# A graph network kernel: puts three groups behind their fetch, an early first message fetch, nodes one step behind the edges

**Profiler page.** One profiled execution on the slowest core, in us unless ns is written; L12 is line 12 of the kernel. 1 busy time (PEld: TensorE's weight loads), 2 busy tenths in 40 slices (PEclk: granted clock), 3 DMA queues, 4 the chain that ended last, 5 costly groups with the idle time before them and its releaser, 6 DMA issues.

```text
span 1866.3 us, 26601 instructions
## 1 busy us (share of the span) xinstructions
PE 1288.2 (69%) x7942; PEld 987.5 (53%) x7942; DVE 1254.8 (67%) x4534; ACT 846.0 (45%) x1831; POOL 1352.6 (72%) x1216
## 2 busy tenths in 40 slices
PE   4777766565556555489898998898898989882000
PEld 3454434344344433367777777777776777771000
DVE  6887864344334433468877777777877778777995
ACT  1121112122111211146665656565666656564999
POOL 7777756777777777777787877878787877854442
PEclk9877877877777877789999999999999999996555
DMA  8999977977776787456656666666666666654885
GB/s 244 303 287 281 287 182 182 241 180 191 178 190 178 179 185 187 112 136 160 151 144 148 146 153 140 152 150 152 153 143 149 145 147 150 160 129 120 276 276 186
DMA packets 323282, 338.47 MB, mean 181 GB/s; under 512 B 159851, under 2 KB 279237, under 8 KB 323141
## 3 DMA queue, kind: packets, MB, share of 16 engines
q1 hardware_dynamic: 257285, 249.61, 45.1%
q0 software_dynamic: 65856, 87.18, 25.3%
HBM read 209.30 MB, written 146.56 MB: 191 GB/s over the span
## 4 chain that ended last, share of the span: by engine, by line
POOL 24%; ACT 9%; issue 9%; DMA 7%; PE 5%; DVE 4%; SPq 1%; ACTq 0%; POOLq 0%; DVEq 0%
POOL arena L527 14%; POOL sum_table L602 10%; ACT arena L747 7%; DMA arena<-node_table 4%; PE bank L1179 3%; DMA arena<-node_table,dst_t 2%; PE bank L1144 1%; DVE arena L953 1%; DVE arena L878 1%; ACT L697 1%; PE bank L1161 1%; PE bank L1140 0%; DVE arena L906 0%; DVE arena L901 0%; ACT arena L694 0%
## 5 line engine op out<-in xcount | busy, mean ns | idle before, releaser
L527 POOL DMA_INDIRECT arena<-m_table,ptr x392 | 379.1, 967 | 132.0 <-issue 116.4
L602 POOL DMA_INDIRECT sum_table<-arena,put_sum x196 | 317.2, 1619 | 77.4 <-issue 56.4
L527 POOL DMA_INDIRECT arena<-node_table,dst_t x196 | 205.7, 1050 | 64.6 <-issue 60.2
L574 POOL DMA_INDIRECT node_table<-arena x196 | 192.4, 982 | 73.1 <-issue 57.0
L845 DVE TENSOR_TENSOR arena<-bank,arena 96x512 f32<-96x512 f32 x49 | 33.6, 687 | 295.8 <-ACT arena L640 295.8
L527 POOL DMA_INDIRECT kept_x<-x,arena x196 | 186.8, 953 | 59.6 <-issue 59.6
L659 ACT ACTIVATE arena<-bank 96x512 f32<-96x512 f32 (+1 forms) x294 | 151.5, 532 | 148.4 <-PE bank L1144 146.0
L1098 PE MATMUL bank<-ident,arena 128*96 128x128 f32 x392 | 78.5, 365 | 197.8 <-DMA arena<-m_table,ptr 197.7
L1144 PEld LDWEIGHTS bank<-ident,arena 128*96 128x96 f32 x1176 | 153.8, 175 | 108.3 <-issue 63.4
L640 ACT ACTIVATE arena<-bank 96x512 f32<-96x512 f32 x49 | 29.1, 594 | 395.9 <-PE bank L1098 395.9
L1098 PEld LDWEIGHTS bank<-ident,arena 128*96 128x96 f32 x392 | 65.4, 225 | 238.9 <-DMA arena<-m_table,ptr 235.5
(11 more groups left out here) (139 smaller groups left out, 3098.4 us busy)
## 6 DMA issues: line engine op xcount, KB each, us to landing
arena<-node_table SPq DMA_DIRECT2D x98, 576.0 KB, 5.7
node_table<-arena SPq DMA_DIRECT2D x49, 768.0 KB
sum_table<-arena SPq DMA_DIRECT2D x51, 400.0 KB
arena<-sum_table SPq DMA_DIRECT2D x48, 400.0 KB, 3.7
arena<-x_columns SPq DMA_DIRECT2D x98, 192.0 KB
node_table<-x SPq DMA_DIRECT2D x48, 384.0 KB, 5.9
out<-arena SPq DMA_DIRECT2D x46, 384.0 KB, 3.3
arena<-src_line SPq DMA_DIRECT2D x98, 128.0 KB, 3.7
```

The source lines that it names most:

```text
L527: return pool.indirect_dma_start(out=into, out_offset=None, in_=table, in_offset=bass.IndirectOffsetOnAxis(ap=idx, axis=0)).then_inc(done, 16)
L574: pool.indirect_dma_start(out=node_table, in_=m12[:, b % 3, j, :], in_offset=None, out_offset=bass.IndirectOffsetOnAxis(ap=put_agg[:, t:t ...
L602: pool.indirect_dma_start(out=sum_table, in_=sums[:, b % 3, j, :], in_offset=None, out_offset=bass.IndirectOffsetOnAxis(ap=put_sum[:, t:t ...
```

**Old kernel.**

| what | us |
|---|---|
| time before, median of 3 runs (1859.39 to 1869.14) | 1862.32 |
| the profiled execution's own time | 1868.05 |
| its span in the trace | 1866.3 |
| whole span: TensorE, VectorE, ScalarE, GpSimd busy | 1288.2, 1254.8, 846.0, 1352.6 |
| 420 to 780 us (layer 2): TensorE, VectorE, ScalarE, GpSimd busy | 197.3, 147.1, 66.7, 268.2 |
| the same: GpSimd idle between transfers without a releaser | 43.4 + 41.2 = 84.6 |
| 830 to 1650 us (attention): TensorE, VectorE, ScalarE, GpSimd busy | 743.9, 640.7, 507.4, 655.5 |
| the same: GpSimd idle between transfers without a releaser | 108.5 + 52.7 = 161.2 |

**Task.**

```python
def _egnn_conv(x, src, dst, edge_attr, W_msg, W_edge, W_root, b):
    msg = x[src] @ W_msg + edge_attr @ W_edge
    agg = jax.ops.segment_max(msg, dst, num_segments=x.shape[0])
    agg = jnp.where(jnp.isneginf(agg), 0.0, agg)
    return agg + x @ W_root + b
...
c1 = leaky_relu(_egnn_conv(X, src, dst, edge_attr, W1_msg, W1_edge, W1_root, b1))
c2 = leaky_relu(_egnn_conv(c1, src, dst, edge_attr, W2_msg, W2_edge, W2_root, b2))
x = _layernorm(x + c2)
...
q, k, v = x[src] @ qW, x[dst] @ kW, x[dst] @ vW          # 4 heads of 24
exp_s = exp(clip(sum(q * k, per head), -10, 10))
w = exp_s / (segment_sum(exp_s, src)[src] + 1e-8)
out = _layernorm(x + (x + segment_sum(w * v, src)))
```

**Modification.** The puts of layer 2 stand three groups behind their fetch instead of two, with four buffers `m12` instead of three. The message fetch of the attention stage's first group is issued before the wait for the puts, into a buffer at the arena's end. The nodes are one step behind the edges instead of two. In the step after the last edges are fetched, the last group's attention and its sums stand in another order against the node work: the products of the first node unit and the last join come after the attention's products, on ScalarE and VectorE alike.

```diff
-    LAG = 2
+    LAG = 1
+    BEHIND = 3
...
-        m12 = carve(3, TG, 2 * D)
+        m12 = carve(BEHIND + 1, TG, 2 * D)
...
-        m2_got = carve(2, TG, D)
+        m2_got = arena[:, ARENA - 2 * TG * D:ARENA].rearrange("p (a b c) -> p a b c", b=TG, c=D)
...
-            for g in range(G + 2):
+            for g in range(G + BEHIND):
                 if g < G:
                     wait(pool, c_root_done, g - 2)
...
-                b = g - 2
+                b = g - BEHIND
...
+            def fetch_m2(s):
+                for j in range(TG):
+                    t = s * TG + j
+                    fetch(m2_got[:, s % 2, j, :], m2_table, ptr[:, t:t + 1], e_m2_got[s % 2])
             wait_all(pool, c_stored, 16)
+            fetch_m2(0)
             wait_all(pool, c_put, PUT)
...
-                    wait(pool, e_src_added, s - 1)
-                    for j in range(TG):
-                        t = s * TG + j
-                        fetch(m2_got[:, s % 2, j, :], m2_table, ptr[:, t:t + 1], e_m2_got[s % 2])
+                    if s > 0:
+                        wait(pool, e_src_added, s - 1)
+                        fetch_m2(s)
...
# ScalarE; TensorE has the same with root() and join() in place of slope_c1() and take_sums()
-                if n1 is not None:
+                if n1 is not None and s < G:
                     slope_c1(k_node[n1])
-                if 0 <= joined < G:
+                if 0 <= joined < G - 1:
+                    take_sums(joined)
...
                     nc.scalar.activation(vals[:, :, D:DV], clipped[:], ACT.Exp).then_inc(e_exp_made, 1)
+                if s == G:
+                    slope_c1(k_node[n1])
+                    take_sums(G - 1)
                 if n1 is not None:
                     slope_c2(k_node[n1])
...
# VectorE
-                if n1 is not None:
+                if n1 is not None and s < G:
                     leaky_c1(k_node[n1])
...
                     made.then_inc(e_val_made, 1)
+                if n1 is not None and s >= G:
+                    leaky_c1(k_node[n1])
+                    unit_sum(k_node[n1], x1_of(n1))
+                    dve.wait_ge(u_pre_made, k_node[n1] + 1)
+                    measured = measure(x1_of(n1), moments[:, w], TG, TG)
+                    measured.then_inc(l_measured, 1)
```

More of the change, by code:

```diff
@@ L164, in gnn_program @@
         c1T = carve(2, GE)
-        m12 = carve(3, TG, 2 * D)
         matched = carve(TG, GE, dt=BF16)
-        carve = carver(arena, ARENA)
+        m12 = carve(BEHIND + 1, TG, 2 * D)
+        in_use = first_free + 3 * TG * D + 2 * GE + TG * GE // 2 + (BEHIND + 1) * TG * 2 * D
+        carve = carver(arena, ARENA - 2 * TG * D)
         raw_nodes = [carve(TG, NODE) for _ in range(RAW_NODES)]
@@ L192, in gnn_program @@
         both_rstd = carve(2, TG)
+        m2_got = arena[:, ARENA - 2 * TG * D:ARENA].rearrange("p (a b c) -> p a b c", b=TG, c=D)
+        assert in_use <= ARENA - 2 * TG * D
         carve = carver(arena, ARENA)
@@ L302, in gnn_program @@
         c_rows_made = sem("c_rows_made")
-        c_stored = ring("c_stored", 3)
-        c_put = ring("c_put", 3)
+        c_stored = ring("c_stored", BEHIND + 1)
+        c_put = ring("c_put", BEHIND + 1)
         c_counted = sem("c_counted")
@@ L468, in _ @@
                     wait(sp, c_rows_made, b + 1)
-                    sp.dma_start(edge_rows(m2_table, b), m12[:, b % 3, :, D:2 * D]).then_inc(c_stored[b % 3], 16)
+                    sp.dma_start(edge_rows(m2_table, b), m12[:, b % (BEHIND + 1), :, D:2 * D]).then_inc(c_stored[b % (BEHIND + 1)], 16)
             wait_all(sp, c_put, PUT)
@@ L574, in _ @@
                         pool.indirect_dma_start(
-                            out=node_table, in_=m12[:, b % 3, j, :], in_offset=None,
+                            out=node_table, in_=m12[:, b % (BEHIND + 1), j, :], in_offset=None,
                             out_offset=bass.IndirectOffsetOnAxis(ap=put_agg[:, t:t + 1], axis=0),
-                        ).then_inc(c_put[b % 3], 16)
+                        ).then_inc(c_put[b % (BEHIND + 1)], 16)
+            def fetch_m2(s):
+                for j in range(TG):
+                    t = s * TG + j
+                    fetch(m2_got[:, s % 2, j, :], m2_table, ptr[:, t:t + 1], e_m2_got[s % 2])
             wait_all(pool, c_stored, 16)
+            fetch_m2(0)
             wait_all(pool, c_put, PUT)
@@ L646, in _ @@
                     wait(act, c_back_done, b + 1)
-                    nc.scalar.copy(m12[:, b % 3, :, D:2 * D], bank[5 + 2 * (b % 2)][:, 0:TG * D].rearrange(
+                    nc.scalar.copy(m12[:, b % (BEHIND + 1), :, D:2 * D], bank[5 + 2 * (b % 2)][:, 0:TG * D].rearrange(
                         "p (j d) -> p j d", d=D)).then_inc(c_rows_made, 1)
                 if 0 <= g < G:
-                    wait(act, *turn(c_put, g - 3, PUT))
-                    wait(act, *turn(c_stored, g - 3, 16))
-                    nc.scalar.copy(m12[:, g % 3, :, 0:D], group_c(g)).then_inc(c_m1_copied, 1)
+                    wait(act, *turn(c_put, g - BEHIND - 1, PUT))
+                    wait(act, *turn(c_stored, g - BEHIND - 1, 16))
+                    nc.scalar.copy(m12[:, g % (BEHIND + 1), :, 0:D], group_c(g)).then_inc(c_m1_copied, 1)
             wait_all(act, c_put, PUT)
@@ L668, in slope_c2, with take_sums @@
                 slope(raw_of(k)[:, :, 0:D], bank[2 + k % 2][:, 0:TG * D].rearrange("p (r d) -> p r d", d=D), u_c2_sloped)
+            def take_sums(b):
+                wait(act, e_joined, b + 1)
+                wait(act, *turn(e_put, b - 3, PUT))
+                nc.scalar.copy(rows_of(sums[:, b % 3]), bank[7][:, 0:TG * DV]).then_inc(e_sums_made, 1)
             def normalize(t, n, at):
@@ L684, in _ @@
                     nc.scalar.copy(unit_xT[0:D, k % 2, :], bank[4][0:D, :]).then_inc(e_dxT_made, 1)
-                if n1 is not None:
+                if n1 is not None and s < G:
                     slope_c1(k_node[n1])
-                if 0 <= joined < G:
-                    wait(act, e_joined, joined + 1)
-                    wait(act, *turn(e_put, joined - 3, PUT))
-                    nc.scalar.copy(rows_of(sums[:, joined % 3]), bank[7][:, 0:TG * DV]).then_inc(e_sums_made, 1)
+                if 0 <= joined < G - 1:
+                    take_sums(joined)
                 if 0 <= b < G:
@@ L975, in _ @@
                     measured = measure(x1_of(n1), moments[:, w], TG, TG)
-                    if s >= G:
-                        measured.then_inc(l_measured, 1)
                 if 0 <= b < G:
@@ L1157, in second, with join @@
                 done.then_inc(u_c2_done, 1)
+            def join(b):
+                wait(pe, e_val_made, b + 1)
+                wait(pe, e_same_made, b + 1)
+                wait(pe, e_sums_made, b)
+                for r in range(TG):
+                    for a in range(r, TG):
+                        at = a * (a + 1) // 2 * P + r * P
+                        done = nc.tensor.matmul(bank[7][:, r * DV:(r + 1) * DV], same[:, at:at + P], vals[:, a, :],
+                                                start=(a == r), stop=(a == TG - 1))
+                done.then_inc(e_joined, 1)
             def turned(rows):
@@ L1169, in _ @@
                     turned(raw_ends[s % 2][:, :, 2 * D:NODE]).then_inc(e_dxT_done, 1)
-                if n1 is not None:
+                if n1 is not None and s < G:
                     root(k_node[n1])
[L1172 to L1181, removed]
+                if 0 <= joined < G - 1:
+                    join(joined)
                 if 0 <= b < G:
@@ L1201, in _ @@
                     done.then_inc(e_kv_done, 1)
+                if s == G:
+                    root(k_node[n1])
+                    join(G - 1)
                 if n1 is not None:
```

**Forecast.** GpSimd was taken to set the pace in the layer-2 and attention stages. The terms 10 + 1 - 2.5 + 5 = 13.5 us, taken off 1862.32 us, gave 1849 us, range 1838 to 1862.

**Effect.** New time over old: 0.992, so faster.

The changed kernel takes 1849.02 us (median of 7 runs, 1845.52 to 1857.49) against 1865.59 us (7 runs, 1856.65 to 1872.08) for the kernel before: ratio 0.992, 95% interval 0.9891 to 0.9949.

The account below looks back on a forecast made before the run.

Parts of the forecast that it names:

- Layer 2: Layer-2 stage: puts three groups behind fill GpSimd's waits of 8.0 and 7.8 us; gain 8 to 13 us, taken as 10.
- The early message fetch: Between the stages: fills GpSimd's 2.30 us standstill, puts the first node fetch back about 3 us; gain 0 to 2, taken 1.
- Nodes one step earlier at the head: Attention stage's start: first sums come about 5 us later, GpSimd has about 3 us to spare; loss 2 to 3 us.
- The middle: Attention stage between its head and tail: the forecast's sum holds no gain or loss for it.
- The feared half microsecond a step: Attention stage: earlier nodes make TensorE late for GpSimd, 0.5 us in each of 49 steps; about 1880 us, slower given 0.06.
- The end: Attention stage's tail: attention ahead of nodes saves about 3.5 us of waits, the dropped step 1 to 3; taken as 5 us.
- The final stage: Last stage of the kernel: stays at about 168 us.

Follow-up runs that it names:

- the nodes' part alone: The changed kernel with layer 2's puts two groups behind again and the first message fetch back behind the wait for the puts: 1856.33 us, ratio 0.9955 to the kernel before.

**Why the prediction was right, and which terms missed.**

The main cause of the outcome is the layer-2 stage. GpSimd sets its pace and in the profiled execution had 15.8 us of waits for put rows there; with the puts three groups behind their fetch the waits are gone, and the stage takes 498.3 us instead of 511.7. That part alone, in the kernel before, took 1855.13 us against 1863.87. The second cause is the end of the attention stage. The rest of the change alone took 1856.33 us, and the whole change with the old order at that end 1852.37 us. The two gains, 8.7 and 7.5 us, make up the whole of 15 to 17 us. That the forecast of 1849 us met the measured 1849.02 us to the decimal is luck. The forecast gain was 13.5 us; it was taken from a median of 1862.32 us, 1.6 to 3.3 us under those of 7 and 21 runs of the same kernel, and a loss that was too small hid part of a gain that was too small.

- **Layer 2, forecast 10 us in a range of 8 to 13: held.** The forecast counted 8.0 us of wait before the first put and 7.8 us before later ones. Less the fixed gap of 0.30 us that each of the eight contains that is 13.4 us, and the profiled stages differ by 13.5. The fetch of group 3 fits wholly in front of the first put, since it needs only the first group's product: the put at 283.70 us starts with a gap of 0.30 us. The stage shortened by 10.7 to 13.5 us by the traces, depending on which execution with puts two behind it is held against, and the timed 8.7 us has an interval of about 5 to 12 us. What the forecast did not see is that the first wait hangs on the execution, on TensorE's clock above all. From 14 to 21 us after the stage's first fetch the granted clock was 0.50 in the trace of before and ScalarE copied the first rows at 21.3 us; in the changed kernel they were 1.00 and 16.2 us, and the four other traces lie in between or at that end (0.61 to 1.00, 20.1 to 16.0 us). In an execution like the last the first wait would have been about 3 us and the stage's gain about 8, an estimate from these rows and close to the timed 8.7.
- **The early message fetch, forecast a gain of 1 us: neither confirmed nor refuted.** It fills a standstill of 2.30 us with 5 us of transfers, so the first node fetch comes 3 us later, and TensorE can't begin without node rows. Without it the kernel took 1848.34 us, so the timed runs show no gain, and the trace shows GpSimd waiting 5.24 us for VectorE a few steps later instead. In the traces the way from the last put to the first put of sums is about 1 us shorter with the early fetch (47.2 and 48.0 us) than without it (48.7 and 48.9), which is the size of the forecast.
- **Nodes one step earlier at the head, forecast a loss of 2 to 3 us: under-sized.** From the last put of layer 2 to the first put of sums it took 44.7 us in both kernels with nodes two steps behind, and 47.2 to 48.9 us in the four with nodes one step behind: 4.0 to 4.2 us without the early fetch. The wait is also another than the forecast's. It had the first sums come 5 us later and reach a first put with 3 us of room, but in all six traces that put starts with the usual gap of 0.30 us and waits for nothing. The time goes into GpSimd's waits ahead of its node fetches, for VectorE's sums of an earlier group: 3.8 us in the attention stage in both kernels of the first kind, 6.0 to 8.0 us in the four of the second.
- **The middle, forecast as unchanged: held.** From the first put of sums to the last node fetch the six traces give 814.4 to 818.1 us with no order among nodes one and two steps behind. The 2.3 us by which before and after differ there are the spread of executions, since the kernel before with the other puts took 815.9 us. The feared half microsecond a step, 24.5 us in 49 steps, does not show. (With its other terms the forecast's own sum for that case is 1883 us or more, not the 1880 it gave.)
- **The end, forecast 5 us: half of what came.** This is the step that failed. The forecast took 3.5 us of waits for node columns and rows (1.90 and 1.56 us ahead of the weight loads; the matmuls themselves stood 1.73 and 0.71 us) and added 1 to 3 us for the dropped step. With both parts the stretch takes 50.3 to 53.9 us instead of 60.2 to 63.1. Three things shorten: the last but one join comes 24.5 to 25.5 us behind the last node fetch instead of 27.5 to 30.4, as nothing waits for node data ahead of it (a join is the 20 matmuls that add up a group's values by `src`); the last join follows it by 11.4 instead of 14.3 to 14.7 us, which the forecast left out; and with one step less the final stage's first load follows the last join by 14.2 to 17.0 us instead of 18.0 to 18.4. The first two come from the order: with the old order and a step less they stay at 29.7 and 14.3 us. The third comes from the dropped step, and is 14.2 us even in the old order. There the last put became the last to end, so the dropped step alone could not have given more. The old order at the end cost 3.4 us in timed runs and about 6 us in the traces.

Summed by the traces: 10.7 to 13.5 us won in layer 2, about 3 lost from there to the first sums, about 9.6 won at the end, 17 to 20 in all; by timed runs 15 to 17. The forecast was 13.5 with layer 2 about right, the head with its early fetch 1.8 us too cheap and the end 4.6 us too small. The final stage stayed as forecast, 168.6 and 168.9 us.

Two pages bear on this. The Trainium skill, "DMA: Bandwidth & Descriptors", section "SWDGE vs HWDGE vs iDMA", says that the descriptors of every transfer issued from GpSimd, indirect ones among them, are computed in software by that engine itself. The trace agrees in so far as GpSimd is busy 0.94 to 1.02 us for each of the 392 indirect fetches and puts of 128 rows in layer 2, and eight of those with their gaps make the step of 10.2 us. The Trainium skill, "Perfetto Trace Analysis", section "Optimization Strategy", says that the same gap repeating on a saturated engine can point to too few buffers. Here it did not: the gap between two transfers is 0.30 us with three buffers and with four, and the waits that the later puts with their fourth buffer removed stood at eight places.

**What to carry to other kernels.**

Where one engine's instruction stream sets the pace of a stage, waits that the list of waits gives for it are time to be had, and issuing independent work ahead of the waiting instruction, with one more buffer, gets them. Take the fixed gap off each wait first, and look at the granted clock in front of it: here about 5 of the 8.0 us of the longest belonged, by estimate, to one execution, most of it to its slow clock. A fill that is longer than the standstill and stands ahead of what the next stage needs first gives little, here about 1 us in the traces and nothing that timed runs could show. At the end of a stage count every step of the chain that is left, not the one wait that the timeline shows, and ask which of two chains ends last once one is shortened. Compare two traces only after seeing how far the same code varies: here 6.5 of the 21.4 us between two spans were the executions'.

**What the runs showed that had not been expected.**

TensorE's granted clock at the end differs by kernel and execution. The same 20 matmuls of the last join take 2.48 us at a granted clock of 1.00 (2.4 GHz) in the changed kernel, and 4.59 us at 0.50 (1.2 GHz) with the nodes' part alone. By stretches of these two traces (start and end, length, then busy time of TensorE, its weight loads, VectorE, ScalarE and GpSimd, granted clock, DMA share, GB/s), the changed kernel:

```profile
1661.80:1664.20 2.40, 2.40 (x21) 2.40 (x22) 0.49 (x1) 0.00 (x0) 0.55 (x1) 1.00 0.29 22
```

and the nodes' part alone:

```profile
1672.10:1676.70 4.60, 4.57 (x21) 4.57 (x22) 0.57 (x1) 0.00 (x0) 0.63 (x1) 0.50 0.16 12
```

In both TensorE had stood idle for 3.1 us just before, waiting for VectorE. So the clock takes about 2 us of the 3.6 us by which the two ends differ. The last but one join ran at 1.00 in all three kernels with the new order and at 0.68 to 0.78 in the three with the old one, where TensorE had waited for node data ahead of it. Whether the order keeps the clock up or three executions fell that way is left open.

The puts that add into `sum_table` land late at the end. In the three kernels with the new order GpSimd waits 5.9 to 6.3 us for the previous group's puts before it may issue the next ones, where the step before it waits 2.2 to 2.4 us. It cost little here, since the sums were ready only 1.8 us earlier in the changed kernel. Whether it would become the next bound of that end was not tested.
